# Linear attention's tail: denominators in two units, key sums first, raw half of the projection ahead, last store in two pieces

## The diff under test

`aden`/`rden` become two units of half the columns each. `avk` copies the key sums first and masks the product last, and the numerators wait for that product. A new step `raw_half` does the raw half of a projection ahead, in a bank that is reserved until the unit `proj` adds the aggregated half. For image 1 the last 512 columns are projected, summed and stored as two pieces of 256. The whole list of steps is reordered: in all 5 taps move from GpSimd to VectorE, `fills.1` (the `memset` of line 1388, for image 1) moves from the front to slot 0, and `q.1.1` into the front. The slots' lines are cut here.

```diff
 # Front.
-warm*8 qf.0.0 fills.0 load_x.0 kf.0.0 k.0.0 mx*2 load_bias load_x.1 mx load_rest mx q.0.0 mx*2 load_stack.0.1.0 mx*2
-k.0.1 mx*4 kf.0.1 load_stack.0.1.k v.0.0 load_stack.0.0.k mx*5 v.0.1 mx*4 q.0.1 load_stack.0.0.0 mx*3 w_qkv.0.0
-w_proj.0.0 mx*2 v.1.1 mx*2 k.1.0 mx*2 mx_rows.0 mx*5 mxT.0.0 mx*2 k.1.1 beff.0.0 mx*2 v.1.0 fills.1 q.1.0 mx*3
+load_x.0 warm*7 kf.0.0 qf.0.0 fills.0 k.0.0 mx*3 load_bias mx*2 q.0.0 mx*5 load_x.1 mx w_qkv.0.0 load_rest k.0.1 mx
+load_stack.0.1.0 mx*3 load_stack.0.1.k kf.0.1 load_stack.0.0.k mx*4 v.1.0 mx*2 load_stack.0.0.0 mx*2 q.0.1 mx*3 v.0.0
+w_proj.0.0 mx*4 k.1.0 mx*3 v.1.1 mx*2 mxT.0.0 mx*2 k.1.1 mx q.1.0 mx*2 q.1.1 beff.0.0 mx_rows.0 mx v.0.1
 # Slot 0.
-scores q.1.1 scores mx*2 load_stack.1.0.k
...
 # Behind all attention.
...
-pool.1.2.0 rnm.1.0 rnm.1.1 dve.1.2.0 dve.1.0.0 pool.1.2.0 rnm.1.3 rnm.1.2 pool.1.2.0 rvk.1.0 dve.1.2.2 qkv.1.5
-dve.1.0.1 rnum.1.1 dve.1.2.0 dve.1.1.1 dve.1.2.2 dve.1.1.0 pool.1.0.0 pool.1.1.0 pool.1.2.0 dve.1.1.0 rden.1.0
-dve.1.2.0 conv.1.14 pool.1.1.2 dve.1.2.1 pool.1.2.2 pool.1.2.0 dve.1.2.0 dve.1.2.2 proj.0.0 l_wide.1.0 pool.1.2.0
-rnum.1.0 rdiv.1.0 pool.1.2.0 rdiv.1.1 dve.1.2.1*2 dve.1.2.0 pool.1.1.2 dve.1.2.0 anm.1.0 dve.1.2.0*3 proj.0.1
-pool.1.2.1 pool.1.2.0 aq.1.0 anm.1.1 anm.1.2 store.1.0 pool.1.2.0 anm.1.3 avk.1.0 aq.1.1 anum.1.0 aden.1.0 l_wide.1.1
-anum.1.1 store.1.1 adiv.1.0 adiv.1.1 proj.1.0 proj.1.1
...
+rnm.1.3 qkv.1.5 pool.1.1.1 rvk.1.0 pool.1.1.2 dve.1.2.2 store.1.0 dve.1.1.2 dve.1.2.0 proj.0.1 dve.1.1.0 rden.1.0
+rden.1.1 pool.1.2.0*2 dve.1.0.0 rnum.1.0 pool.1.2.0 dve.1.1.2 l_wide.1.0 dve.1.2.2 pool.1.1.0 dve.1.2.0*2 store.1.1
+store.1.2 rnum.1.1 pool.1.1.0 pool.1.2.2 conv.1.14 dve.1.2.0 dve.1.2.1 pool.1.2.0 dve.1.2.1 rdiv.1.1 dve.1.2.2
+proj.0.0 pool.1.2.1 rdiv.1.0 pool.1.2.1 anm.1.1 pool.1.2.0*2 aq.1.0 dve.1.2.0 anm.1.0 anm.1.2 raw_half.1.2
+raw_half.1.1 pool.1.2.0 anm.1.3 avk.1.0 aq.1.1 raw_half.1.0 anum.1.0 aden.1.0 aden.1.1 l_wide.1.1 anum.1.1 adiv.1.0
+adiv.1.1 proj.1.0 proj.1.1 proj.1.2
...
-        last, used, held = {}, {}, {}
+        last, used, held, reserved = {}, {}, {}, {}
+        self.early = set()
...
+                if at > tail:
+                    names = [name for name in TAIL_BANKS if name not in reserved.values()]
...
+            if kind == "raw_half":
+
+                key = ("proj", *step[1:])
+                while TAIL_BANKS[turn % len(TAIL_BANKS)] in reserved.values():
+                    turn += 1
+                reserved[key] = TAIL_BANKS[turn % len(TAIL_BANKS)]
+                turn += 1
+                self.bank[key], self.bank_wait[key] = reserved[key], last.get(reserved[key])
+                self.early.add(key)
             if kind == "unit":
                 key = step[1:]
                 names = FRONT_BANKS if at < main else TAIL_BANKS if at > tail else ["misc"]
-                name = names[turn % len(names)]
-                turn += 1
+                while names[turn % len(names)] in reserved.values():
+                    turn += 1
+                name = reserved.pop(key, None)
+                if name is None:
+                    name = names[turn % len(names)]
+                    turn += 1
                 engine = "act" if on_act(key) else "dve"
                 totals[engine] += 1
                 self.unit[key] = len(self.unit)
                 self.freed[key] = totals[engine]
-                self.bank[key], self.bank_wait[key] = name, last.get(name)
+                self.bank[key] = name
+                self.bank_wait.setdefault(key, last.get(name))
                 last[name] = (engine + "_freed", totals[engine])
                 held[name] = at
...
+def proj_columns(b, i):
+
+    if b and i:
+        return slice(HALF + (i - 1) * 256, HALF + i * 256)
+    return half(i)
...
                     wait_unit_free(sp, "proj", b, i)
-                    sp.dma_start(out[b][:, half(i)], x_sb[:, b, half(i)]).then_inc(out_stored, 16)
-            sp.wait_ge(out_stored, 16 * HALVES * BATCH)
+                    sp.dma_start(out[b][:, proj_columns(b, i)], x_sb[:, b, proj_columns(b, i)]).then_inc(
+                        out_stored, 16)
+            sp.wait_ge(out_stored, 16 * STORES)
...
                 if name[1:] == "den":
                     pe.wait_ge(k_sums_ready, rows_of_side(b, side) + 1)
-                    for j in range(HALVES if side else len(CHUNKS[b])):
-                        wait_unit_free(pe, *(("aq", b, j) if side else ("qkv", b, j)))
-                    for n in range(KT):
+                    if side:
+                        wait_unit_free(pe, "aq", b, i)
+                    else:
+                        wait_unit_free(pe, "qkv", b, chunk_of(b, half(i).stop - 1))
+                    for n in range(i * KT // HALVES, (i + 1) * KT // HALVES):
                         ins = pe.matmul(to[:, n * LH:n * LH + LH], q_act[side][:, tile(n)], k_sums[side][:, :],
                                         start=True, stop=True)
                     return ins
                 if name[1:] == "num":
-                    pe.wait_ge(k_sums_ready, rows_of_side(b, side) + 1)
+                    wait_unit_free(pe, name[0] + "vk", b, 0)
                     if side:
                         wait_unit_free(pe, "aq", b, i)
                     else:
...
+                if ("proj", b, i) not in COUNT.early:
+                    raw_product(b, i, to)
+                wait_unit_free(pe, "adiv", b, min(i, 1))
+                at = proj_columns(b, i)
+                return pe.matmul(to[:, 0:at.stop - at.start], w_proj_t[:, 1, :], l_agg[:, at], start=False, stop=True)
+
+            def raw_product(b, i, to):
+
+                wait_unit_free(pe, "rdiv", b, min(i, 1))
+                at = proj_columns(b, i)
+                pe.matmul(to[:, 0:at.stop - at.start], w_proj_t[:, 0, :], l_raw[:, b, at], start=True, stop=False)
...
+                    if key not in COUNT.early:
+                        wait_bank(key)
+                    product(*key, bank(key)).then_inc(unit_full, 1)
+                elif kind == "raw_half":
+
+                    key = ("proj", *step[1:])
                     wait_bank(key)
-                    product(*key, bank(key)).then_inc(unit_full, 1)
+                    raw_product(*step[1:], bank(key))
...
                 if name in ("rvk", "avk"):
                     side = "ra".index(name[0])
                     n = rows_of_side(b, side) + 1
-                    dve.tensor_tensor(vk[side][:, :], src[:, 0:128], same_head[:, :], ALU.mult)
-                    dve.tensor_copy(k_sum[:, side:side + 1], src[:, 128:129]).then_inc(dve_freed, 1)
-                    wait_unit_free(dve, *key)
+                    dve.tensor_copy(k_sum[:, side:side + 1], src[:, 128:129]).then_inc(k_sum_ready, 1)
+                    dve.wait_ge(k_sum_ready, n)
                     dve.tensor_scalar(k_sums[side][:, :], same_head[:, 0:128:LD], k_sum[:, side:side + 1], None,
                                       ALU.mult).then_inc(k_sums_ready, 1)
+                    dve.tensor_tensor(vk[side][:, :], src[:, 0:128], same_head[:, :], ALU.mult).then_inc(dve_freed, 1)
                     return
                 if name in ("rden", "aden"):
                     side = "ra".index(name[0])
-                    dve.tensor_scalar(l_den[:, side, :], src[:, 0:KT * LH], EPS, None, ALU.add).then_inc(dve_freed, 1)
+                    part = slice(i * KT * LH // HALVES, (i + 1) * KT * LH // HALVES)
+                    dve.tensor_scalar(l_den[:, side, part], src[:, part], EPS, None, ALU.add).then_inc(dve_freed, 1)
                     wait_unit_free(dve, *key)
-                    for j in range(HALVES):
-                        part = slice(j * KT * LH // HALVES, (j + 1) * KT * LH // HALVES)
-                        dve.reciprocal(l_rden[:, side, part], l_den[:, side, part]).then_inc(l_rden_ready, 1)
+                    dve.reciprocal(l_rden[:, side, part], l_den[:, side, part]).then_inc(l_rden_ready, 1)
                     return
                 if name in ("rdiv", "adiv"):
                     to = l_agg[:, half(i)] if name == "adiv" else l_raw[:, b, half(i)]
                     wait_unit_free(dve, name[0] + "num", b, i)
                     ins = dve.tensor_tensor(to, src, to, ALU.mult)
                 if name == "proj":
-                    ins = dve.tensor_tensor(x_sb[:, b, half(i)], src, x_sb[:, b, half(i)], ALU.add)
+                    at = proj_columns(b, i)
+                    ins = dve.tensor_tensor(x_sb[:, b, at], src[:, 0:at.stop - at.start], x_sb[:, b, at], ALU.add)
                 ins.then_inc(dve_freed, 1)
```

More of the change, by code:

```diff
@@ L176 @@
+w_proj.0.0 mx*4 k.1.0 mx*3 v.1.1 mx*2 mxT.0.0 mx*2 k.1.1 mx q.1.0 mx*2 q.1.1 beff.0.0 mx_rows.0 mx v.0.1
 # Slot 0.
-scores q.1.1 scores mx*2 load_stack.1.0.k
+scores fills.1 mx*2 scores
 # Slot 1.
-scores mx*3 pw_full scores weigh padding load_stack.1.1.k mx
+scores mx*2 scores
 # Slot 2.
-scores mx load_stack.0.0.1 scores mx*2 weigh mx_rows.1 mx*2 load_conv_w
```

(152 more changed lines are left out.)

3 lines of the change are left out of this document (1 added, 2 removed).

## What the kernel has to compute

```python
# 1. softmax attention over S = 1024 positions, 8 heads of 16, on x (16, 128, 32, 32)
qkv = xs @ W_proj + b_proj
w = softmax(einsum('bshd,bthd->bsth', q, k) * 16 ** -0.5, axis=2)
x = einsum('bsth,bthd->bshd', w, v).reshape(b, s, 128) @ W_out + b_out + xs
# 2. linear attention on x, 16 heads of 8 "raw" and 16 "aggregated"
qkv = conv1x1(x, w_qkv)                              # 384 channels
agg = grouped_conv1x1(depthwise5x5(qkv, w_dw), w_pw) # 384 channels
q, k = relu(q), relu(k);  v = [v, 1]
vk = einsum('bhdn,bhen->bhde', v, k)
out = einsum('bhde,bhen->bhdn', vk, q)
out = out[:, :, :-1] / (out[:, :, -1:] + 1e-15)      # the appended 1 gives the denominator
return x + conv1x1(out, w_proj)                      # w_proj: 256 inputs, raw half and aggregated half
```

## The kernel as it stood

| what | value |
|---|---|
| time, median of 2 runs | 353.61 us (351.07 to 356.16) |
| the profiled execution's own time | 351.33 us |
| span of its slowest core | 349.6 us |
| busy, share of the span: TensorE, VectorE, ScalarE, GpSimd | 94%, 83%, 68%, 42% |
| chain that ended last, by engine | TensorE 67%, VectorE 17%, issue 5%, GpSimd 4% |
| mean granted TensorE clock of the slowest core | 0.990 |

### One profiled run, no edit

One profiled execution on the slowest core, in us unless ns is written; L12 is line 12 of the kernel. 1 busy time (PEld: TensorE's weight loads), 2 busy tenths in 40 slices (PEclk: granted clock), 3 DMA queues, 4 the chain that ended last, 5 costly groups with the idle time before them and its releaser, 6 DMA issues.

```text
span 349.6 us, 6463 instructions; the slowest of 8 cores (344.6 to 349.6 us)
## 1 busy us (share of the span) xinstructions
PE 327.4 (94%) x2288; PEld 149.3 (43%) x2288; DVE 291.3 (83%) x509; ACT 236.1 (68%) x362; POOL 146.5 (42%) x139
## 2 busy tenths in 40 slices
PE   7897789999999999999999999999899979989986
PEld 2352323232234333233464434444465555765663
DVE  7789889989987889999989798799886866986933
ACT  1542556667649789978969787877887857665640
POOL 3736591003001213535245653752126757956510
PEclk9999989999999999999999999999999999999998
DMA  5269395003000030010510150004600130000001
GB/s 137 65 116 124 63 130 70 2 5 90 1 2 0 2 86 8 3 45 0 125 30 3 29 121 7 0 1 96 145 3 3 42 95 3 2 0 2 31 30 61
DMA packets 16320, 15.55 MB, mean 44 GB/s; under 512 B 6640, under 2 KB 12704, under 8 KB 16288
## 3 DMA queue, kind: packets, MB, share of 16 engines
q1 hardware_dynamic: 15864, 15.14, 21.5%
q10 hardware_dynamic: 424, 0.00, 0.1%
HBM read 1.76 MB, written 1.05 MB: 8 GB/s over the span
## 4 chain that ended last, share of the span: by engine, by line
PE 67%; DVE 17%; issue 5%; POOL 4%; DMA 3%; ACT 3%; POOLq 0%; SPq 0%; ACTq 0%; DVEq 0%
PE o_ps L1136 15%; PE st L1120 13%; PE mxs L1097 12%; DVE dw L1425 7%; DVE mx_half L1396 5%; PE misc L999 4%; POOL dw L890 4%; PE misc L967 3%; DMA bq<-in_L_conv_b_proj 2%; PE misc L1097 2%; PE misc L961 2%; PE mxs L1089 2%; PE misc L982 1%; PE st L1089 1%; DVE k_stack L1388 1%
## 5 line engine op out<-in xcount | busy, mean ns | idle before, releaser
L890 POOL TENSOR_TENSOR dw<-dw,dw_product 128x448 f32<-128x448 f32 (+3 forms) x95 | 107.5, 1145 | 141.7 <-ACT dw_product L1268 101.9
L1396 DVE TENSOR_REDUCE mx_half<-mxs 128x1 f32<-128x512 f32 x203 | 131.3, 681 | 14.1 <-PE mxs L1097 10.9
L1221 ACT ACTIVATE probs<-st 128x1024 f32<-128x1024 f32 x86 | 86.2, 1023 | 33.1 <-PE st L1120 32.6
L1425 DVE SCALAR_TENSOR_TENSOR dw<-padded,w_dw_sb,dw 128x448 f32<-128x448 f32 (+3 forms) x105 | 77.3, 765 | 12.7 <-POOL dw L890 12.1
L1120 PE MATMUL st<-q_stack,k_stack 99*128 99x512 bf16 (+1 forms) x320 | 75.3, 338 | 2.4 <-issue 0.9
L1097 PE MATMUL mxs<-k_stack,q_stack 96*128 96x512 bf16 x189 | 65.7, 384 | 4.9 <-DVE mx_half L1396 4.6
L1268 ACT ACTIVATE dw_product<-padded,w_dw_sb 128x448 f32<-128x448 f32 (+3 forms) x95 | 58.4, 646 | 4.0 <-POOL dw L890 3.9
L1136 PE MATMUL o_ps<-probs,v_sb 128*32 128x512 f32 (+1 forms) x432 | 46.6, 522 | 0.2 <-ACT probs L1221 0.2
L1120 PEld LDWEIGHTS st<-q_stack,k_stack 99*128 99x128 bf16 x320 | 29.4, 98 | 34.8 <-issue 11.7
L1097 PEld LDWEIGHTS mxs<-k_stack,q_stack 96*128 96x128 bf16 x189 | 17.2, 97 | 55.3 <-DVE mx_half L1396 42.2
L1221 ACT ACTIVATE l_raw<-st 128x1024 f32<-128x1024 f32 x21 | 21.5, 1022 | 6.1 <-PE st L1120 6.1
(11 more groups left out here) (227 smaller groups left out, 415.8 us busy)
## 6 DMA issues: line engine op xcount, KB each, us to landing
q_stack<-dw SPq DMA_DIRECT2D x48, 64.0 KB, 2.6
k_stack<-dw SPq DMA_DIRECT2D x24, 128.0 KB, 6.0
k_stack<-padded SPq DMA_DIRECT2D x32, 81.0 KB, 2.1
k_stack<-padded SPq DMA_DIRECT2D x16, 126.0 KB, 2.4
k_stack<-padded SPq DMA_DIRECT2D x16, 72.0 KB, 2.1
x_all<-in_x SPq DMA_DIRECT2D x4, 256.0 KB, 5.4
out<-x_all SPq DMA_DIRECT2D x4, 256.0 KB, 2.0
q_stack<-mx_part SPq DMA_DIRECT2D x18, 4.0 KB
```

The lines of the kernel that those rows point to most:

```text
L890: pool.tensor_tensor(acc, acc, dw_product[:, adds % PRODUCTS, 0:n], ALU.add).then_inc(pool_adds, 1)
L1221: act.activation(probs_of(s, i), st[:, heads, :], ACT.Exp, scale=SCALE).then_inc(probs_ready, 1)
L1396: dve.tensor_reduce(mx_half[:, g % 2, at, kh:kh + 1], banks[COUNT.bank[step]], AX.X, ALU.max).then_inc(mx_taken, 1)
L1425: ins = dve.scalar_tensor_tensor(out=acc, in0=taps_of(b, c, t, tap), scalar=w, in1=acc, op0=ALU.mult, op1=ALU.add)
```

## Expected

Every link of the chain behind image 1's taps was taken to count, with TensorE nearly always busy in the slots. Tail 3 us, start 1 and taps 0.5 sum to 4.5 us; from 351.07 us, allowing for spread, 347.5 us, range 343 to 352.

## Timing with the edit

The kernel now needs 1.3% more time.

The changed kernel takes 358.6 us (median of 11 runs, 356.04 to 363.37) against 353.84 us before (10 runs). The ratio is 1.0134, 95% interval 1.0068 to 1.0200: slower by 1.3%. The ratio leaves out disturbed executions and the medians keep them, so the two can differ in the experiments too.

The account below looks back on a forecast made before the run.

Parts of the forecast that it names:

- 1 us of gain for the front: Start: the 3.47 us fill at 40.49 us moves behind the first scores, q's projection moves ahead; 1 us gain.
- a shortage of taps between 260 and 330 us: Strongest way to a slower kernel: new order starves VectorE and TensorE of taps there, losing 6 us, about 354.5 us.
- the likeliest of the three chances given: Whole kernel: within 2% 0.59, against faster by over 2% 0.35 and slower by over 2% 0.06.
- The tail: Behind image 1's taps: early raw halves, pieces of 256, split denominators and key sums ahead give about 3 us.
- The denominators: Before the first reciprocal: two units halve 1.85 us, key sums save 0.3, a 0.86 us raw product precedes numerators; 0.5 net.
- Raw halves and pieces: Last projections of image 1: early raw halves save about 2.2 us, pieces of 256 an estimated 0.4 us.
- the reordered taps of the last image: Behind attention: five more taps on VectorE, five fewer on GpSimd, may cost or give a microsecond; set to 0.5 us gain.
- Its worst case: Between 260 and 330 us: VectorE, TensorE and GpSimd wait for each other over taps; 6 us lost, about 354.5 us.

## Looking back

### Why the prediction was wrong

**Main cause.** The kernel became slower because the new order of the front (projections and row maxima ahead of the attention) lets TensorE's clock fall from 2.4 to 1.2 GHz on some cores. In the profiled execution it fell on two cores, at 12 and 19 us, and came back at about 50 us on both; in each of 13 executions at least two cores had a low mean clock (under 0.958 over the span). The slowest core sets the time. With the old front put back and everything else of the change kept, the kernel took 348.6 us and 0.984 of the kernel before, with none of 32 core spans low; with the new front it took 358.6 us, with 40 of 104 low. The new front alone, put into the kernel before, raised that kernel's median from 354.1 to 360.6 us, with 24 of 88 core spans low against 5 of 104.

**The step that failed.** The prediction counted 1 us of gain for the front, because a 3.47 us fill left the chain ahead of the first scores, and left the clock out of the sum. In place of that gain, the stretch up to the first scores was 11.8 and 15.3 us longer on the two cores that fell than on one that did not fall there, each counted from a step just ahead of the fall. The prediction's only way to a slower kernel was a shortage of taps between 260 and 330 us, and that did not come: on a core without a long stay, the stretch from the last weighing to the product of v and k (the vk product) went from 53.7 to 51.7 us. The direction and the range (343 to 352 us) failed with the front. With the old front put back the kernel took 348.6 us, inside that range. That the measured time still lies within 2% of the time before, the likeliest of the three chances given, is luck: a loss that was not in the sum outweighed the gains that were.

**How the falls come.** The new order puts five and then six steps of 16-row maximum products between the first projections, where the old one puts four and four. The new early order alone, with the rest of the old front, had four of eight cores at 0.50 for 14 to 17 us in its profiled execution, where the whole old front had no stay longer than 7 us there; the kernel took 352.5 us against 348.6 us. So it brings falls, but it is not the whole of the loss. With four and four restored, the transposes of w_qkv moved back and v.0.0 put behind kf.0.1, only 4 of 48 core spans were low and the time was 352.0 us, and the falls came at 23 us or later. But moving v.0.0 alone gave nearly as much (353.2 us, 4 of 40), so the share of the maxima in that gain is not shown.

**How long they last.** In the old front two projections stand side by side (kf.0.1 and v.0.0). In the new one each has maxima or small transposes on both sides until 46 us on a fallen core. Moving v.0.0 back beside kf.0.1 took the changed kernel to 353.2 us, and a fallen core was seen to rise in that pair at 26 to 27 us instead of at 50, while another passed the pair and stayed low until 45 us. The Trainium skill says in "TensorE: Matmul & The Clock Gate", Part 1, that "the default state is throttled, and activity releases the throttle". The trace agrees in part: the fallen core above rose inside a pair of full projections. But a core of the changed kernel stood at 0.50 from 20 to 50 us while its rows have TensorE busy for 5.00 us of every 5.

**What stays open.** Ten full-array warming matmuls among the maxima did not help (367.1 us, 19 of 48 low), so it is not known which property of the early order starts the fall. Late input is one candidate, since the new front also changes the order of the first loads, and no run changed the loads alone. The two cores of the changed kernel that fell for long had the longest waits ahead of the fall of all eight (3.02 and 2.33 us, the next 1.24 us). But a wait is neither enough nor needed. With the old front a core that waited 2.27 us fell at 8 us and was back by 12 us, and one that waited 2.06 us did not fall. With v.0.0 moved back a core fell without any wait of 0.3 us between its instructions and stayed at 0.50 for 31 us.

**The tail: right mechanism, somewhat too large.** The prediction gave about 3 us for early raw halves, pieces of 256 and split denominators. On a core that was at the full clock there before and after, the stretch from the vk product to the end of the span went from 15.45 to 13.71 us, 1.74 us less.
- The denominators held: the first copy of the reciprocals started 336.05 - 329.15 = 6.90 us behind the vk product's start before and 333.45 - 327.19 = 6.26 us after, 0.64 us against 0.5 forecast.
- Between the two copies 0.32 us went back: from the start of the first to the end of the second it was 1.14 us before and 1.46 us after, with two reciprocals of half the columns each ahead of them.
- Raw halves and pieces were sized at 2.6 us. From the end of the second copy to the end of the last residual sum it was 4.94 us before and 3.23 us after, 1.71 us. That is the term of the tail that was sized too high. The 1.65 us raw product that the forecast took from the slowest core had run at a granted clock of 0.59; on the chain of the core at the full clock it took 0.86 us.
- The end was not free: from the last residual sum to the end of the span it was 2.47 us before and 2.76 us after, with three stores in the queue. So 0.64 - 0.32 + 1.71 - 0.29 gives the 1.74 us.

The slowest core of before around that product, with the granted clock third from the end, and the same product on the chain of the other core:

```profile
342.00:344.00 2.00, 2.00 (x4) 0.81 (x4) 0.72 (x2) 0.00 (x0) 0.00 (x0) 0.59 0.02 4
```
```profile
337.96 0.86 PE o_ps L1051 x2
```

**The stages.** The front's forecast gain of 1 us was 0.5 us at the first scores (41.04 to 40.53 us) and nothing at the last weighing (275.42 and 275.48 us), since the fill came back on the chain at 40.33 us. The stretch with the reordered taps of the last image, up to the vk product, gave 1.96 us where 0.5 us was forecast. All in all this core gained 3.7 us of the 4.5 us in the sum; that the tail's shortfall and the taps' surplus nearly cancel is luck. The forecast was taken from the lower of the two times then known, 351.07 us; ten runs had a median of 353.84 us, and 4.5 us less is 349.3 us. Its worst case does not add up: 347.5 us and a loss of 6 us make 353.5 us, not 354.5.
